# A state-space scan over 16 images: another order of the steps on every engine, and eight C tiles instead of four

### Which function is being tuned?

```python
# 16 images of 16x16 pixels and 64 channels
x = x + sigma * attention(x)                    # small attention block over pooled keys
# four directions of the pixel order, each a sequence of L = 256 steps
hs, gate = split(rmsnorm(x) @ W_in.T)           # I = 128 channels each
hs = silu(conv4(hs) + conv_b)
dt, Bm, Cm = ...                                # from hs; N = 16 states
state = exp(dt * A[n]) * state + dt * B[n] * hs # for each n, step by step
y = sum over n of state * C[n] + hs * Dp
out = rmsnorm(x + (y * silu(gate)) @ W_out.T)
o = layernorm(mean of the four directions of out)
```

### What does the change do?

Every engine's list of steps is put in another order, and `c_all` has eight tiles instead of four, so a C load waits for the product eight states earlier and not four. No instruction is added or left out, and `KINDS`, the PSUM tiles and the other rings are as they were. The lists of `finish` (the last image) are reordered as well, in the same manner, and are left out here; the lists of the stage that repeats for 15 images are whole.

```diff
--- before.py
+++ after.py
@@ -22,7 +22,7 @@
 EPS = 1e-5
 STOP = 1e25
 A_MAX = -1e-20
-H_RING, C_RING, IN_RING, B_RING, D_RING, X2_RING, A_RING = 8, 4, 4, 4, 4, 3, 2
+H_RING, C_RING, IN_RING, B_RING, D_RING, X2_RING, A_RING = 8, 8, 4, 4, 4, 3, 2
 
 PADDED = L + 8
 PHI, G, THETA = 0, 32, 64
...
@@ -391,43 +391,41 @@
                 store_out(j)
 
             def steps(b, done, coming, later):
+                load_c(b, 2)
+                load_c(b, 3)
                 load_b(b, 7)
-                load_c(b, 2)
-                load_b(b, 8)
-                load_c(b, 3)
                 load_c(b, 4)
                 load_c(b, 5)
+                load_b(b, 8)
                 load_b(b, 9)
+                if later:
+                    load_x(later)
+                load_b(b, 11)
                 load_c(b, 6)
-                load_b(b, 11)
                 load_c(b, 7)
                 load_b(b, 12)
-                if later:
-                    load_x(later)
-                load_b(b, 14)
                 load_c(b, 8)
                 load_c(b, 9)
+                load_c(b, 10)
+                load_b(b, 14)
+                load_c(b, 11)
                 load_b(b, 15)
-                load_c(b, 10)
-                load_c(b, 11)
-                if coming:
-                    store_bc(coming)
                 load_c(b, 12)
-                if coming:
-                    load_b(coming, 1)
                 load_c(b, 13)
                 load_c(b, 14)
+                if coming:
+                    store_bc(coming)
+                    load_b(coming, 1)
                 load_c(b, 15)
                 if coming:
+                    load_c(coming, 0)
                     load_b(coming, 2)
                     load_b(coming, 3)
-                    load_c(coming, 0)
                     load_b(coming, 5)
                     load_c(coming, 1)
+                    load_b(coming, 6)
                 if done:
                     store_out(done)
-                if coming:
-                    load_b(coming, 6)
 
             program(sp, prologue, steps, finish)
             sp.wait_ge(stored, 16 * IMAGES)
...
@@ -715,64 +713,66 @@
             def steps(b, done, coming, later):
                 if done:
                     sum_state(done, 13)
-                if coming:
-                    mean_square(coming)
-                if done:
                     sum_state(done, 14)
                     sum_state(done, 15)
+                if coming:
+                    mean_square(coming)
+                if done:
                     y_turn(done, 0)
                     y_turn(done, 1)
                     hid_residual(done)
                     hid_proj(done)
+                sum_state(b, 0)
+                sum_state(b, 1)
+                if done:
                     hid_mean(done)
                 turn_input(b, 4)
                 if coming:
                     conv(coming, 0)
-                sum_state(b, 0)
-                sum_state(b, 1)
+                sum_state(b, 2)
+                if done:
+                    out_mean(done)
                 if coming:
                     gate_proj(coming)
-                if done:
-                    out_mean(done)
-                if coming:
                     conv(coming, 1)
                     step_proj(coming, 1)
+                sum_state(b, 3)
+                skip(b, 0)
+                if coming:
                     step_proj(coming, 0)
-                sum_state(b, 2)
-                skip(b, 0)
+                sum_state(b, 4)
+                sum_state(b, 5)
                 turn_input(b, 10)
                 if coming:
                     bc_proj(coming)
-                sum_state(b, 3)
-                if coming:
                     bt_turn(coming)
-                sum_state(b, 4)
                 if later:
                     qkv(later)
-                if coming:
-                    dut_turn(coming, 0)
-                    dut_turn(coming, 1)
-                sum_state(b, 5)
-                turn_input(b, 13)
                 sum_state(b, 6)
                 sum_state(b, 7)
+                if coming:
+                    dut_turn(coming, 0)
                 sum_state(b, 8)
-                skip(b, 1)
-                sum_state(b, 9)
+                turn_input(b, 13)
+                if coming:
+                    dut_turn(coming, 1)
                 if later:
                     scores(later)
+                sum_state(b, 9)
                 sum_state(b, 10)
+                skip(b, 1)
+                if done:
+                    out_square(done)
                 sum_state(b, 11)
-                if done:
-                    out_square(done)
+                sum_state(b, 12)
+                if later:
+                    attn_turn(later)
                 if coming:
                     turn_input(coming, 0)
                 if later:
-                    attn_turn(later)
                     attn_out(later)
                 if done:
                     out_final(done)
-                sum_state(b, 12)
 
             program(pe, prologue, steps, finish)
 
...
@@ -1018,19 +1018,18 @@
                 out_copy(j)
 
             def steps(b, done, coming, later):
+                ps_decay(b, 1)
                 if coming:
                     residual(coming)
-                ps_decay(b, 1)
-                act_input(b, 10)
                 if done:
                     y_copy(done, 0)
                     y_copy(done, 1)
                 ps_decay(b, 2)
+                act_input(b, 10)
                 if coming:
                     rms_inverse(coming)
                 ps_decay(b, 3)
                 sb_decay(b, 4)
-                sb_decay(b, 10)
                 if done:
                     hid_squares(done)
                 if coming:
@@ -1052,7 +1051,7 @@
                     gate_silu(coming)
                     exp_table(coming)
                 ps_decay(b, 8)
-                sb_decay(b, 13)
+                sb_decay(b, 10)
                 ps_decay(b, 9)
                 if coming:
                     softplus(coming)
@@ -1062,18 +1061,17 @@
                 if coming:
                     bt_copy(coming)
                 act_input(b, 13)
-                if coming:
-                    dut_copy(coming, 0)
-                ps_decay(b, 12)
-                if coming:
-                    dut_copy(coming, 1)
                 if later:
                     theta_copy(later)
+                ps_decay(b, 12)
+                sb_decay(b, 13)
+                if coming:
+                    dut_copy(coming, 0)
+                    sb_decay(coming, 0)
+                    dut_copy(coming, 1)
+                ps_decay(b, 14)
                 if coming:
                     act_input(coming, 0)
-                ps_decay(b, 14)
-                if coming:
-                    act_input(coming, 4)
                 ps_decay(b, 15)
                 if later:
                     softmax_exp(later)
@@ -1082,7 +1080,7 @@
                 if later:
                     attn_copy(later)
                 if coming:
-                    sb_decay(coming, 0)
+                    act_input(coming, 4)
                 if done:
                     out_copy(done)
 
...
             def steps(b, done, coming, later):
+                product(b, 3)
                 scan_input(b, 8)
-                product(b, 3)
+                product(b, 4)
                 scan_input(b, 9)
-                product(b, 4)
                 scan_input(b, 11)
+                scan_input(b, 12)
                 product(b, 7)
-                scan_input(b, 12)
                 scan_input(b, 14)
                 if coming:
                     scan_weight(coming)
@@ -1170,14 +1168,13 @@
                 product(b, 10)
                 scan_input(b, 15)
                 product(b, 12)
+                product(b, 13)
                 if coming:
                     scan_input(coming, 1)
-                product(b, 13)
-                if coming:
                     scan_input(coming, 2)
                     scan_input(coming, 3)
+                    product(coming, 0)
                     scan_input(coming, 5)
-                    product(coming, 0)
                     scan_input(coming, 6)
                     scan_input(coming, 7)
 
...
@@ -1370,9 +1367,9 @@
             def steps(b, done, coming, later):
                 scan(b, 0)
                 scan(b, 1)
+                if done:
+                    gated(done)
                 product(b, 1)
-                if done:
-                    gated(done)
                 scan(b, 2)
                 if coming:
                     rms(coming)
```

More of the change, by code:

```diff
@@ L371, in finish @@
                 load_c(j, 2)
+                load_c(j, 3)
                 load_b(j, 7)
+                load_c(j, 4)
+                load_c(j, 5)
                 load_b(j, 8)
-                load_c(j, 3)
-                load_c(j, 4)
                 load_b(j, 9)
```

(144 more changed lines are left out.)

### Where does the old version spend its time?

How to read it: one execution, slowest core, us unless ns; L and a number is a source line. 1 busy time by engine, 2 the same in 40 slices (tenths; PEclk the granted TensorE clock), 3 DMA queues, 4 the chain that set the end, 5 groups by cost and what they waited for, 6 DMA issues and landing times.

```text
span 868.7 us, 13179 instructions
## 1 busy us (share of the span) xinstructions
PE 663.1 (76%) x4034; PEld 493.8 (57%) x4034; DVE 778.0 (90%) x529; ACT 775.7 (89%) x1482; POOL 769.6 (89%) x354
## 2 busy tenths in 40 slices
PE   8468777687877778677777977768687677877797
PEld 6247465474755657375554846547475565746543
DVE  2499998998999999999999998999989999999973
ACT  4899999899998999999998999989989998998751
POOL 0589999898988999998998989999899998999992
PEclk9679999998988999999998999989999998999999
DMA  1788879698797978988797787979889797888870
GB/s 45 254 311 287 304 245 352 227 327 287 277 305 245 332 287 292 329 289 289 250 348 271 267 302 252 351 238 322 293 274 311 248 344 253 286 312 289 282 254 4
DMA packets 73429, 239.74 MB, mean 276 GB/s; under 512 B 12816, under 2 KB 16144, under 8 KB 73360
## 3 DMA queue, kind: packets, MB, share of 16 engines
q1 hardware_dynamic: 73360, 238.91, 79.0%
HBM read 235.73 MB, written 3.15 MB: 275 GB/s over the span
## 4 chain that ended last, share of the span: by engine, by line
ACT 25%; POOL 19%; DMA 18%; PE 15%; issue 12%; DVE 10%; SPq 1%; ACTq 0%; POOLq 0%; DVEq 0%
DMA c_all<-bc_dram 12%; POOL inp L1120 9%; POOL state L1128 8%; ACT scaled L909 8%; ACT ps_x L879 6%; DMA b_all<-bc_dram 6%; DVE ps_x L1287 5%; PE ps_x L595 3%; PE ps_y L616 2%; ACT decay L886 2%; DVE state L1296 2%; POOL du L1110 2%; PE ps_y L621 1%; PE ps_w L549 1%; PE ps_w L502 1%
## 5 line engine op out<-in xcount | busy, mean ns | idle before, releaser
L1120 POOL TENSOR_TENSOR inp<-du,b_all 128x1024 f32<-128x1024 f32 x190 | 446.1, 2362 | 73.4 <-DVE ps_x L1287 29.9
L1287 DVE TENSOR_TENSOR_SCAN ps_x<-ps_x,inp 128x1024 f32<-128x1024 f32 x132 | 301.4, 2284 | 12.3 <-ACT ps_x L879 12.2
L1128 POOL TENSOR_TENSOR state<-state,c_all 128x1024 f32<-128x1024 f32 x124 | 291.9, 2362 | 8.3 <-DVE state L1287 5.5
L621 PE MATMUL ps_y<-packed,state 128*128 128x128 f32 x1920 | 243.6, 279 | 0.0
L621 PEld LDWEIGHTS ps_y<-packed,state 128*128 128x128 f32 x1920 | 224.0, 145 | 30.1 <-issue 28.5
L879 ACT ACTIVATE ps_x<-step,a_neg 128x1024 f32<-128x1024 f32 x190 | 210.7, 1109 | 14.9 <-DVE state L1296 7.1
L1296 DVE TENSOR_TENSOR state<-ps_x,c_all 128x1024 f32<-128x1024 f32 x132 | 160.7, 1218 | 14.8 <-issue 11.5
L1280 DVE TENSOR_TENSOR_SCAN state<-decay,ps_x 128x1024 f32<-128x1024 f32 x66 | 149.8, 2271 | 21.9 <-PE ps_x L595 21.8
L909 ACT ACTIVATE scaled<-dut,bt 128x128 f32<-128x128 f32 x528 | 160.7, 390 | 0.1
L1287 DVE TENSOR_TENSOR_SCAN state<-ps_x,inp 128x1024 f32<-128x1024 f32 x58 | 132.1, 2280 | 8.7 <-issue 8.1
L595 PE MATMUL ps_x<-packed,scaled 128*128 128x128 f32 x528 | 89.0, 325 | 64.2 <-DVE state L1296 60.2
(11 more groups left out here) (134 smaller groups left out, 766.8 us busy)
## 6 DMA issues: line engine op xcount, KB each, us to landing
c_all<-bc_dram SPq DMA_DIRECT2D x256, 512.0 KB, 6.2
b_all<-bc_dram SPq DMA_DIRECT2D x190, 512.0 KB, 6.8
bc_dram<-bc_rows SPq DMA_DIRECT2D x64, 32.0 KB, 1.6
xa<-in_x_t SPq DMA_DIRECT2D x16, 64.0 KB, 5.0
out<-ofin SPq DMA_DIRECT2D x16, 64.0 KB, 3.0
packed<-in_packed SPq DMA_DIRECT2D x1, 635.0 KB, 4.6
packed<-in_packed SPq DMA_DIRECT2D x1, 129.0 KB, 2.2
w_qkv<-in_w_qkv SPq DMA_DIRECT2D x1, 64.0 KB, 2.1
```

Of the source, the lines that this page charges most:

```text
L621: last = mm(ps_y[:, 128 * k:128 * (k + 1)], state[n % H_RING][:, 128 * k:128 * (k + 1)], ident, is_transpose=True, start=(n == 0 and k % ( ...
L1120: tt(inp[i % IN_RING][:, :], du[b.buf][:, :], b_all[i % B_RING][:, :], ALU.mult).then_inc(pool_inputs, 1)
L1128: tt(state[n % H_RING][:, :], state[n % H_RING][:, :], c_all[n % C_RING][:, :], ALU.mult).then_inc(pool_products, 1)
L1287: v.tensor_tensor_scan(held if KINDS[b.num][n] == "P" else x, x, inp[i % IN_RING][:, :], 0.0, ALU.mult, ALU.add).then_inc(scans, 1)
```

### How long did it take before?

| | before |
|---|---|
| time, median of 3 runs | 868.38 us (867.95 to 871.13) |
| the profiled execution: its own time, its span | 870.51 us, 868.7 us |
| VectorE (DVE) busy | 778.0 us (90%) |
| ScalarE (ACT) busy | 775.7 us (89%) |
| GpSimd (POOL) busy | 769.6 us (89%) |
| TensorE (PE) busy | 663.1 us (76%) |
| TensorE's granted clock, whole span | 0.92 |
| DMA, mean over the span | 276 GB/s |
| `c_all` loads | 256 of 512 KB, 6.2 us from issue to landing |
| `b_all` loads | 190 of 512 KB, 6.8 us from issue to landing |

### Did it help?

Change in run time: -3.0%.

| | before | after |
|---|---|---|
| time, median (4 runs each) | 868.44 us (867.95 to 871.13) | 843.25 us (841.51 to 844.93) |
| ratio, 95% interval | 1 | 0.9704 (0.9676 to 0.9732) |
| the profiled execution: its own time, its span | 870.51, 868.7 us | 843.38, 841.6 us |
| busy share DVE, ACT, POOL | 90, 89, 89% | 92, 92, 91% |
| TensorE's granted clock, whole span | 0.92 | 0.946 |

The kernel became 3.0% faster, 25.2 us, where 12 us had been forecast. Busy times hardly moved (DVE 778.0 to 773.6 us, ACT 775.7 to 774.1, POOL 769.6 to 768.8), so idle time was saved, nearly all of it in the repeated stage. The instruction that writes `xn` on VectorE comes once an image. Before, it started at 44.28 and, 13 images later, at 711.82 us: 51.35 us an image. After, it started at 42.71 and 685.35 us: 49.43 us.

A forecast was written before the change was run, and what follows sets the result against it. VectorE, ScalarE and GpSimd nearly full bound the kernel, leaving only VectorE's 2.7 us idle of 52 to win. Up to 2.1 us an image, counted as 0.8, gives 12 us over 15 images: 868.4 - 12 = 856 us, range 843 to 868.

The forecast's parts named there:

- The floor of 49.3 us: Repeated stage: with no work removed, VectorE's 49.33 us busy in 52 was taken as the least time for an image.
- The first piece: VectorE's 1.59 us wait before the scan of n = 4: earlier squares on ScalarE should save some 1.1 us an image.
- The second piece: VectorE's idle 1.05 us before a product waiting for a late C load: with eight tiles this wait goes.
- the discount: Cut from up to 2.1 to 0.8 us an image, since in-order lists turn part of gains into other waits.
- The way to the other side: Sums before `hid_mean`, or another reordered step, delay scans 0.5 us an image: about 876 us; slower had chance 0.11.

### Why was the prediction wrong?

The direction was right; the size was not: 12 us forecast, 25.2 us measured.

**What bounds the kernel.** The prediction said that VectorE, ScalarE and GpSimd are nearly full together, that no work is removed and that only VectorE's idle time, 2.7 us of 52, can be won. That held: busy times stayed within 0.6%, and an image went from 51.35 to 49.43 us. The floor of 49.3 us was read from a stretch of 52 us as though that were one image; 49.33 us busy in 52 is 48.7 us in an image of 51.35, so there was a little more to win.

**The first piece, the wait before the scan of n = 4.** The prediction gave it 1.1 us an image, through ScalarE's earlier squares. With one decay moved behind the squares and nothing else, the kernel took 0.9853 of its time (some 13 us), and this wait fell from 14.8 to 0.2 us in 680 us, about 1.1 us an image. So the piece existed. But the prediction left out the other half of that wait: TensorE had stood idle 2.92 us, and its next work, `hid_mean` and the turn, then came at the lower clock, 2.08 and 1.68 us in place of 1.12 and 1.04. That run won part of this too: its wait before `hid_mean` was at most 1.95 us, and 3 of 13 groups of `hid_mean` took over 1.3 us, 8 of 13 before. In the whole change the wait for turned inputs fell from 14.8 to 6.9 us, which is 0.6 us an image.

**The second piece, the C loads.** The prediction took 1.05 us an image from one wait. Over 680 us these waits add up to 8.4 us, 0.6 us an image, and eight tiles with the new order of loads alone brought 0.4% (0.9958), as VectorE's waits for turned inputs grew from 14.8 to 18.7 us. The tiles matter in another way: the whole change with four tiles is 6.3% slower than the kernel before (1.0632), as B loads then stand behind blocked C loads; with the old order of loads as well it is 2.7% faster (0.9732).

**The step that failed** is the discount. From up to 2.1 us an image the prediction went down to 0.8, because in-order lists would turn part of each gain into another wait, of VectorE for GpSimd's inputs or ScalarE's decays; 1.92 us were measured. The two pieces that it named gave 0.6 us each, 1.2 of their 2.1 us. A third wait of VectorE, that for late decays before "P" scans (input and product from GpSimd), which had no term in the sum and was rather feared to grow, gave 0.6 us as well (8.1 us in 680, to none). Only the wait for decays before the other scans with GpSimd's input grew, from 6.5 to 8.8 us in 680. The sum had no term for what TensorE's idle time costs the others. The prediction counted ScalarE's 3.5 us of idle time an image as a limit and did not ask what it consisted of: in 680 us ScalarE's waits for TensorE were 31.6 us, of which 11.7 us at the copy of the B and C rows, and after the change they are 10.9 and 1.4 us.

**The main cause** is idle time of TensorE in the kernel before, which lowered its clock, and which the new lists of TensorE and ScalarE shorten; these two lists alone give 2.6 of the 3.0% (0.9741). In its old list TensorE stood idle for some 3 us twice an image, before `hid_mean` and before the turn of n = 10. TensorE's own longest waits from 100 to 780 us of the kernel before:

```profile
PE ps_x L595 <- DVE state L1296: 47.1, 19, 3.5
PE ps_w L549 <- ACT hsq L925: 37.3, 13, 2.9
```

The columns are us in total, times, longest. In the kernel after, the first is 22.1 us, and TensorE's waits before `hid_mean` are 27.2 us (22.8 + 4.4). In many images of the kernel before the granted clock then went to 0.50, the level of 1.2 GHz (8 of 13 groups of `hid_mean` and 20 of 52 groups of turned inputs took over 1.3 us; 3 of 13 and 7 of 55 after the change), just while VectorE and ScalarE waited for what followed. Adding 16 matmuls of zeros in the second of these gaps, with no other change, made the kernel 1.5% faster (0.9846). No data comes earlier by that, so the clock is shown to be the cause there. Moving two sums into the first gap, as the change does, gave 1.7% (0.9834), of which part may be the order. Both together gave 0.9743 at a granted clock of 1.00 from 100 to 780 us. That is as much as the new lists of TensorE and ScalarE give together (0.9741) and nearly what the whole change gives (0.9704). The new lists put useful work into the same gaps: the sums of n = 0 and 1 ahead of `hid_mean`, and those of n = 4 and 5 right ahead of the turn of n = 10. The Trainium skill, page "TensorE: Matmul & The Clock Gate", Part 1, says: "the default state is throttled, and activity releases the throttle." The traces agree: the granted clock was 0.50 after an idle stretch (424 to 426 us of the kernel before), and 1.00 from 100 to 780 us with both stretches filled.

The changed kernel does not keep the clock up everywhere, 0.95 from 100 to 780 us. It still falls after an idle stretch, but later in the image. Stages of 2 us of the kernel after (busy us and instructions of PE, PEld, DVE, ACT, POOL, then the granted clock):

```profile
547.00:549.00 2.00, 0.05 (x1) 0.08 (x1) 1.88 (x2) 1.99 (x5) 2.00 (x2) 1.00 1.02 416
549.00:551.00 2.00, 2.00 (x4) 0.66 (x4) 1.97 (x2) 1.98 (x2) 2.00 (x2) 0.74 1.02 358
551.00:553.00 2.00, 1.22 (x2) 0.50 (x2) 2.00 (x2) 1.35 (x4) 2.00 (x2) 0.50 1.03 393
...
559.00:561.00 2.00, 2.00 (x22) 1.83 (x24) 2.00 (x2) 1.98 (x2) 2.00 (x2) 1.00 0.86 348
```

Here the second convolution, which comes after a wait of 2.39 us, pays (ScalarE waits 0.64 us for it), while the turn of n = 10, at 559.92 us, is back at the full level and takes 1.04 us.

**The way to the other side.** The prediction feared that the sums of n = 0 and 1, put ahead of `hid_mean`, would delay the scans. Moved alone, they made the kernel 1.7% faster: they fill time in which TensorE had nothing to do.

**What stays open.** How the 2.6% of the two lists divides between the clock and ScalarE's earlier squares: the three single edits (squares ahead of a decay, zero matmuls, two sums moved) give 1.5, 1.5 and 1.7% and so overlap, as the two lists together give 2.6%, and TensorE's new list without ScalarE's was not timed. That the zero matmuls with the two sums and the two new lists reach the same time is no proof of the same cause, as little is left to win in either: VectorE's waits in 680 us were 38.6 us before, and are 14.0 and 22.8 us there. That ScalarE's new list can't stand alone is shown: it costs 10.6%. Where, is read from its trace only: TensorE's old list then waits 4.26 us for a copy and 4.20 us for the squares. The last 0.3%, from 0.9732 with the lists of the four computing engines alone to 0.9704 with everything, fits what tiles and loads gave alone, 0.4%, but the intervals overlap.

### What carries over to other kernels?

Where an in-order engine waits, look at what stands behind the wait: work of TensorE right after an idle stretch may run at half the clock, and others wait for just that work. Compare the durations of equal instruction groups in the timeline (here 1.04 against 1.65 or 1.94 us for the turn of one input) and the granted clock of 2 us stages before pricing such a wait, and put independent work, even matmuls that add zeros, ahead of it. Lists of engines that feed each other can't be judged one at a time: ScalarE's new list alone cost 10.6%, and the whole change without its four more tiles 6.3%, in a change that gains 3.0%.

### What did the runs show of the hardware that was not expected?

The idle stretches are short for such a price: 2.92 and 2.98 us, in a kernel whose TensorE is busy 76% of the time. Not each of them brings the clock down: in the kernel before the turn of n = 10 took 1.06 us at 321.48 and 1.65 us at 422.47 us, after equal waits of 2.98 us. Shorter ones do it too at times: in the kernel after, `hid_mean` took 1.12 us at 142.36 and 2.07 us at 341.75 us, after equal waits of 2.32 us. And with 3.74 us of useless matmuls an image added to TensorE the kernel was 1.5% faster.
